# Two causal attentions in a six-block kernel: a new order of scores, transposes and values, copies shared by two engines, output transposes in halves

### What is the reference?

```python
    x = x + _L0_xattn_ref(_layernorm(x, axis=-1), ctx_512, ...)
    x = x + _L0_attn_ref(_layernorm(x, axis=-1), L0_attn_wq, ...)      # first attention
    x = x + _L0_ffn_ref(_layernorm(x, axis=-1), ...)                   # experts
    x = x + _L1_xattn_ref(_layernorm(x, axis=-1), ctx_512, ...)        # second attention
    x = x + _L1_attn_ref(_layernorm(x, axis=-1), ...)                  # retention
    x = x + _L1_ffn_ref(_layernorm(x, axis=-1), ...)
...
    # _L0_attn_ref: 32 query heads of 16, 8 key and value heads
        scores = jnp.einsum('bskgd,btkd->bkgst', q, k) * sm_scale
        scores = jnp.where(causal, scores, jnp.asarray(-jnp.inf, dtype=scores.dtype))
        probs = jax.nn.softmax(scores, axis=-1)
        out = jnp.einsum('bkgst,btkd->bskgd', probs, v)
        out = out.reshape(B, S, D_MODEL)
        return bitlinear(out, wo)
...
    # _L1_xattn_ref: 16 heads of 32, keys and values from the first 64 rows of the context that the mask leaves
        scores = jnp.where(causal, scores, jnp.finfo(scores.dtype).min)
        attn = jax.nn.softmax(scores, axis=-1)
        out = jnp.einsum('bhqk,bhkd->bhqd', attn, vh)
        out = out.transpose(0, 2, 1, 3).reshape(b, sq, H)
        return out @ Wout.T
```

### What does the change do?

In the first attention TensorE now runs all four banks' scores first, then transposes 0, 1, 2, values 0, transposes 3, values 1, 2, 3. The transposes go to banks 5, 6, 4 and 2, so no transposition waits for a bank to be copied. In the second attention both scores come first, then both transposes, then both values. The transposed probabilities of banks 1 and 3 are copied by VectorE, those of 0 and 2 by ScalarE. VectorE's list is: all maxima and subtractions, the copy of bank 1, the division of bank 0, the copy of bank 3 (first attention), the other divisions. ScalarE's list in the second attention puts the copy of bank 0 ahead of the second exponential.

The output transposes come in two halves, in banks 1 and 5. ScalarE copies the first half, VectorE the second, and the projection waits for the second half's copy only ahead of its third product. In the first attention both halves follow the last division; in the second the first half follows bank 0's division.

The fillers change too: in the first attention two ahead of values 0 and of values 3 and three ahead of the output transposes (25 before, 7 after); in the second seven ahead of each bank's transposes, two ahead of values 0, three ahead of each half of the output transposes (21 before, 22 after). No transfer is added, and the other blocks stay as they are. `ak_sb` is now called `akp_sb` and counts the keys and VectorE's copies.

The removed loops stand in the code above; the lines of the diff that matter are:

```diff
+        att_T_bank = (5, 6, 4, 2)
...
-                for i in range(n + 2):
...
+                def exp_bank(m):
+                    act.wait_ge(asub[a], m + 1)
+                    p = att_prob[a][:, m].rearrange("p h t -> p (h t)")
+                    act.activation(p, p, ACT.Exp, scale=exp_scale).then_inc(aexp[a], 1)
+
+                def probT_even_copy(m):
+                    act.wait_ge(at2_ps[a], m + 1)
+                    act.activation(att_probT[a][:, m].rearrange("p j t -> p (j t)"), ps[:, att_T_bank[m], :],
+                                   ACT.Copy).then_inc(at2_sb[a], 1)
+
+                exp_bank(0)
+                if a == 0:
+                    exp_bank(1)
+                    exp_bank(2)
+                    probT_even_copy(0)
+                    exp_bank(3)
+                    probT_even_copy(2)
+                else:
+                    probT_even_copy(0)
+                    exp_bank(1)
+                act.wait_ge(aoT_ps[a], 1)
+                act.activation(att_oT[a][:, 0:2, :].rearrange("p c t -> p (c t)"), ps[:, 1, 0:256], ACT.Copy,
+                               scale=sc_vo if a == 0 else 1.0).then_inc(at2_sb[a], 1)
...
-                for i in range(n + 3):
...
-                dve.wait_ge(aoT_ps[a], 1)
-                oT = att_oT[a].rearrange("p c t -> p (c t)")
+                for i in range(n):
+                    dve.wait_ge(as_ps[a], i + 1)
+                    s = ps[:, (3, 4, 2)[i % 3], :].rearrange("p (h t) -> p h t", h=8)
+                    mx = att_mx[i % 2]
+                    link(dve.tensor_reduce(mx, s, AX.X, ALU.max))
+                    dve.tensor_tensor(att_prob[a][:, i], s, mx.unsqueeze(2).broadcast_to([P, 8, S]),
+                                      ALU.subtract).then_inc(asub[a], 1)
+
+                def probT_odd_copy(m):
+                    dve.wait_ge(at2_ps[a], m + 1)
+                    dve.tensor_copy(att_probT[a][:, m].rearrange("p j t -> p (j t)"),
+                                    ps[:, att_T_bank[m], :]).then_inc(akp_sb[a], 1)
+
+                def divide(m):
+                    dve.wait_ge(ao_ps[a], m + 1)
+                    o = ps[:, 7 if m % 2 == 0 else 0, 0:8 * (hd + 1)].rearrange("p (h e) -> p h e", h=8)
+                    rec = att_rec[m % 2]
+                    link(dve.reciprocal(rec, o[:, :, hd]))
+                    dve.tensor_tensor(outs[m], o[:, :, 0:hd], rec.unsqueeze(2).broadcast_to([P, 8, hd]),
+                                      ALU.mult).then_inc(ao_sb[a], 1)
+
+                probT_odd_copy(1)
+                divide(0)
                 if a == 0:
-                    dve.tensor_scalar(oT, ps[:, 1, :], sc_vo, None, ALU.mult).then_inc(aoT_sb[a], 1)
+                    probT_odd_copy(3)
+                for m in range(1, n):
+                    divide(m)
+                dve.wait_ge(aoT_ps[a], 2)
+                oT = att_oT[a][:, 2:4, :].rearrange("p c t -> p (c t)")
+                if a == 0:
+                    dve.tensor_scalar(oT, ps[:, 5, 0:256], sc_vo, None, ALU.mult).then_inc(aoT_sb[a], 1)
                 else:
-                    dve.tensor_copy(oT, ps[:, 1, :]).then_inc(aoT_sb[a], 1)
+                    dve.tensor_copy(oT, ps[:, 5, 0:256]).then_inc(aoT_sb[a], 1)
...
+                def bank_scores(i):
...
+                    ins.then_inc(as_ps[a], 1)
+
+                def bank_transposes(m):
+                    if a == 1:
+                        keep_clock(7, 1)
+                    pe.wait_ge(aexp[a], m + 1)
+                    for j in range(4):
+                        ins = pe.transpose(ps[:, att_T_bank[m], j * P:(j + 1) * P],
+                                           att_prob[a][:, m, 2 * j:2 * j + 2, :].rearrange("p h t -> p (h t)"), ident)
+                    ins.then_inc(at2_ps[a], 1)
+
+                def bank_values(m):
+                    if m == 0:
+                        pe.wait_ge(av_sb[a], 1)
+                    if m in (0, 3):
+                        keep_clock(2, 1)
+                    if m % 2 == 0:
+                        pe.wait_ge(at2_sb[a], m // 2 + 1)
+                    else:
+                        pe.wait_ge(akp_sb[a], m // 2 + 2)
+                    if m >= 2:
+                        pe.wait_ge(ao_sb[a], m - 1)
+                    w = 2 * (hd + 1)
+                    for j in range(4):
+                        for b in range(B):
+                            ins = pe.matmul(ps[S * b:S * b + S, 7 if m % 2 == 0 else 0, j * w:j * w + w],
+                                            att_probT[a][:, m, j, S * b:S * b + S],
+                                            att_v[a][:, b, j if a == 0 else 4 * m + j].rearrange("p two e -> p (two e)"),
+                                            start=True, stop=True)
+                    ins.then_inc(ao_ps[a], 1)
+
+                def output_transposes(half, banks):
+                    pe.wait_ge(ao_sb[a], banks)
+                    src = att_o[a].rearrange("p (c q) -> p c q", c=C)
+                    for c in range(2):
+                        ins = pe.transpose(ps[:, (1, 5)[half], c * P:(c + 1) * P], src[:, 2 * half + c, :], ident)
+                    ins.then_inc(aoT_ps[a], 1)
+
+                if a == 0:
+                    bank_scores(0)
+                    bank_scores(1)
+                    bank_scores(2)
+                    bank_scores(3)
+                    bank_transposes(0)
+                    bank_transposes(1)
+                    bank_transposes(2)
+                    bank_values(0)
+                    bank_transposes(3)
+                    bank_values(1)
+                    bank_values(2)
+                    bank_values(3)
+                else:
+                    bank_scores(0)
+                    bank_scores(1)
+                    bank_transposes(0)
+                    bank_transposes(1)
+                    bank_values(0)
+                    bank_values(1)
+                keep_clock(3, 3)
+                output_transposes(0, n if a == 0 else 1)
+                if a == 1:
+                    keep_clock(3, 3)
+                output_transposes(1, n)
+                residual(2, ln, True)
+                pe.wait_ge(at2_sb[a], 3 if a == 0 else 2)
                 for c in range(C):
+                    if c == 2:
+                        pe.wait_ge(aoT_sb[a], 1)
                     ins = pe.matmul(ps[:, 2, :], att_oT[a][:, c, :], e_wo[:, c, :], start=False, stop=(c == C - 1))
```

More of the change, by code:

```diff
@@ L282, in build @@
         asum_done, sign_done, wsum_ps, wscale_done = map(sem, ("asum_done", "sign_done", "wsum_ps", "wscale_done"))
-        aq_ps, aq_sb, akv_ps, ak_sb, av_sb, as_ps, asub, aexp, at2_ps, at2_sb, ao_ps, ao_sb, aoT_ps, aoT_sb, ap_ps = (
+        aq_ps, aq_sb, akv_ps, akp_sb, av_sb, as_ps, asub, aexp, at2_ps, at2_sb, ao_ps, ao_sb, aoT_ps, aoT_sb, ap_ps = (
             [sem(f"{n}{i}") for i in range(2)] for n in
-            ("aq_ps", "aq_sb", "akv_ps", "ak_sb", "av_sb", "as_ps", "asub", "aexp", "apt_ps", "apt_sb", "ao_ps", "ao_sb",
+            ("aq_ps", "aq_sb", "akv_ps", "akp_sb", "av_sb", "as_ps", "asub", "aexp", "apt_ps", "apt_sb", "ao_ps", "ao_sb",
              "aoT_ps", "aoT_sb", "aproj_ps"))
@@ L782, in make_k @@
                                                     m32.unsqueeze(2).broadcast_to([P, 4, P]), ALU.mult)
-                    ins.then_inc(ak_sb[a], 1)
+                    ins.then_inc(akp_sb[a], 1)
                 def make_v():
@@ L1328, in attention @@
-                keep_clock(5, 3)
-                pe.wait_ge(ao_sb[a], n)
-                src = att_o[a].rearrange("p (c q) -> p c q", c=C)
-                for c in range(C):
-                    ins = pe.transpose(ps[:, 1, c * P:(c + 1) * P], src[:, c, :], ident)
-                ins.then_inc(aoT_ps[a], 1)
-                residual(2, ln, True)
-                pe.wait_ge(aoT_sb[a], 1)
-                for c in range(C):
+                def bank_scores(i):
+                    if i >= 3:
+                        pe.wait_ge(asub[a], i - 2)
+                    if i == 2:
+                        pe.wait_ge(av_sb[a], 1)
+                    bank = (3, 4, 2)[i % 3]
+                    pe.matmul(ps[:, bank, :], identb[:, :], maskb[:, :, :].rearrange("p h t -> p (h t)"),
+                              start=True, stop=False)
+                    chunks = [i] if a == 0 else [2 * i, 2 * i + 1]
+                    pe.wait_ge(aq_sb[a], chunks[-1] // 2 + (2 if a == 0 else 1))
+                    pe.wait_ge(akp_sb[a], 1)
+                    for m, c in enumerate(chunks):
+                        w = 512 // len(chunks)
+                        heads = range(0, 8) if a == 0 else range(4 * c, 4 * c + 4)
+                        for b in range(B):
+                            ins = pe.matmul(ps[S * b:S * b + S, bank, w * m:w * m + w].rearrange("p (h t) -> p h t", t=S),
+                                            att_qT[a][:, c, S * b:S * b + S],
```

(3 more changed lines are left out.)

55 lines of the change are left out of this document (removed).

### Where does the old version spend its time?

How to read it: one execution, slowest core, us unless ns; L and a number is a source line. 1 busy time by engine, 2 the same in 40 slices (tenths; PEclk the granted TensorE clock), 3 DMA queues, 4 the chain that set the end, 5 groups by cost and what they waited for, 6 DMA issues and landing times.

```text
span 365.8 us, 5114 instructions
## 1 busy us (share of the span) xinstructions
PE 355.6 (97%) x2079; PEld 217.4 (59%) x2079; DVE 145.2 (40%) x319; ACT 91.2 (25%) x181; POOL 35.7 (10%) x72
## 2 busy tenths in 40 slices
PE   7898999999999999999999999999999999999997
PEld 6797677777778565756544443344356545554455
DVE  2128555777552126436103212311356344563131
ACT  1011344556442002311312221221113025130110
POOL 1005000000000010011000000000028310011210
PEclk9999999999999999999999999999999999999999
DMA  7999999900002500025489898899969920000000
GB/s 255 426 419 443 421 422 429 404 20 2 0 2 67 222 0 2 2 63 225 168 349 438 343 418 351 341 406 381 442 243 423 426 101 0 2 0 0 0 0 30
DMA packets 7799, 79.41 MB, mean 217 GB/s; under 512 B 992, under 2 KB 1760, under 8 KB 2912
## 3 DMA queue, kind: packets, MB, share of 16 engines
q1 hardware_dynamic: 7776, 79.09, 52.8%
HBM read 78.82 MB, written 0.26 MB: 216 GB/s over the span
## 4 chain that ended last, share of the span: by engine, by line
PE 88%; DVE 5%; DMA 3%; issue 1%; ACT 1%; SPq 1%; ACTq 0%
PE ps L1395 10%; PE ps L1568 9%; PE ps L1132 8%; PE ps L1155 7%; PE ps L1422 4%; PE ps L1224 4%; PE ps L1499 4%; PE ps L1144 4%; PE ps L1382 4%; PE ps L1441 3%; DMA ra<-in_wq 3%; PE ps L1355 3%; PE ps L1082 2%; PE ps L1337 2%; PE ps L1433 2%; PE ps L1275 2%
## 5 line engine op out<-in xcount | busy, mean ns | idle before, releaser
L1395 PE MATMUL ps<-rd,ra 128*64 128x384 f32 x224 | 38.9, 489 | 0.0
L1155 PEld LDWEIGHTS ps<-rd,ra 128*128 128x128 f32 x256 | 29.9, 192 | 4.4 <-issue 4.1
L1155 PE MATMUL ps<-rd,ra 128*128 128x128 f32 x256 | 31.3, 275 | 0.0
L1132 PE MATMUL ps<-rd 128*128 128x512 f32 x64 | 30.2, 594 | 0.0
L1395 PEld LDWEIGHTS ps<-rd,ra 128*64 128x64 f32 x224 | 15.5, 137 | 24.3 <-issue 24.3
L892 DVE SCALAR_TENSOR_TENSOR ra<-ra,ps 128x192 f32<-128x192 f32 x14 | 5.0, 354 | 61.3 <-ACT ra L567 61.3
L1568 PE MATMUL ps<-rd,xnT 128*128 128x512 f32 x64 | 28.0, 593 | 0.0
L476 ACT ACTIVATE ra<-ps,sv 128x1024 f32<-128x1024 f32 x16 | 17.8, 1114 | 35.1 <-DVE sv L718 35.1
L1033 PE MATMUL ps<-ones 128*128 128x256 bf16 x177 | 24.9, 286 | 1.0 <-POOL ones L397 1.0
L718 DVE TENSOR_REDUCE sv<-ps 128x1 f32<-128x1024 f32 x16 | 19.6, 1222 | 12.5 <-PE ps L1132 12.5
L1033 PEld LDWEIGHTS ps<-ones 128*128 128x128 bf16 x177 | 17.6, 102 | 7.0 <-issue 3.4
(11 more groups left out here) (260 smaller groups left out, 504.7 us busy)
## 6 DMA issues: line engine op xcount, KB each, us to landing
rd<-in_ring SPq DMA_DIRECT2D x7, 2560.0 KB, 8.7
rd<-in_ring SPq DMA_DIRECT2D x7, 2048.0 KB, 9.6
rd<-in_f1gu SPq DMA_DIRECT2D x8, 1024.0 KB, 13.1
rb<-in_wb SPq DMA_DIRECT2D x1, 5120.0 KB, 34.6
ra<-in_e SPq DMA_DIRECT2D x2, 2560.0 KB, 16.6
rb<-in_b SPq DMA_DIRECT2D x1, 5120.0 KB, 21.2
ra<-in_wr SPq DMA_DIRECT2D x4, 1152.0 KB, 16.3
rd<-in_ring SPq DMA_DIRECT2D x2, 2304.0 KB, 14.6
```

The source lines that it names most:

```text
L1132: ins = pe.matmul(ps[:, 2 * (u % 2) + half, :], rows, kvT[:, u % 2, half * 512:half * 512 + 512], start=True, stop=True)
L1155: ins = pe.matmul(ps[:, 6, 0:P], probT_x[u % 2][:, j, :], kvr[:, u % 2, j, :], start=(j == 0), stop=(j == J - 1))
L1395: ins = pe.matmul(ps[CAP * e:CAP * e + CAP, 2 + p % 2, 0:2 * I0].rearrange("p (g n) -> p g n", g=2), moe_xq[q % 2][:, c, CAP * e4:CAP * e4 ...
```

### How long did it take before?

| what | us |
|---|---|
| median of 3 runs | 367.62 |
| lowest and highest | 366.87, 367.95 |
| profiled execution | 367.68 |
| its span, first to last instruction | 365.8 |
| TensorE busy in it | 355.6 |

### Faster or slower?

New time over old: 0.9927, so faster.

The changed kernel takes 364.52 us (median of 20 runs, 363.77 to 366.84) against 367.11 for the kernel before in 20 runs of its own. The ratio is 0.9927, with a 95% interval of 0.9914 to 0.9941: 2.2 to 3.2 us less. The forecast was 2.25 us less, at 365.4.

A forecast was written before the change was run, and what follows sets the result against it. TensorE's order of work was taken to bound the kernel (busy 97% of the span). First attention 2.0 plus second 0.25 made 2.25 us off 367.68, giving 365.43, predicted as 365.4, range 364.4 to 366.5.

The forecast's parts named there:

- The widening: Forecast range stretched from 364.6 to 366.3 out to 364.4 to 366.5 for the spread of a median of few runs.
- First attention: Term for the first attention's new order and fewer fillers: 2.0 us won, bounds 1.5 to 2.4.
- V0: First attention, values step of bank 0 on TensorE: forecast to start at 147.92.
- V1: Values step of bank 1: forecast start 149.01 in the first attention, 283.53 in the second (before 283.83).
- V3: First attention, values step of bank 3: TensorE gets there at 150.51; VectorE's copy and division allow 150.50.
- The new wait: First attention: bank 3's values need bank 3's copy and bank 1's division on VectorE; costs nothing, but no margin.
- Second attention: Term for the second attention: 0.25 us won, bounds from 0.15 lost to 0.6 won.
- T1: Second attention, transposes of bank 1: forecast to start at 282.07 instead of 281.43, 0.64 later.
- the fillers hold it: Second attention: fillers let the output transposes' second half start only at 285.28, though the division would allow 284.99.
- VectorE as the bound: Rival, first attention: VectorE's copies come out of step with TensorE, 0.7 lost; 366.5 with the second attention's lower end; chance 0.12.
- A load that takes the gain back: Rival: the experts wait for a load that doesn't move, so the time stays at 367.6; chance 0.05.
- The clock: Rival: with fewer first-attention fillers the clock falls to 1.2 GHz from the output transposes on; 4.6 more, 370.0; chance 0.07.

The follow-up runs named there:

- the doubled copy: Changed kernel with bank 3's first-attention copy done twice on VectorE: first mask product to the statistics behind the projection 16.56 us, against 15.97; one run.

### Why was the prediction right, point by point?

**What bounds.** Right: TensorE's order sets the time, and what comes off it arrives at the end whole. The experts' 111.42 us didn't move.

**The number.** The measured 364.52 is 0.12 above the lower end of the range. As a gain, 2.59 by medians and 2.94 by stretches, it lies inside the bounds of the terms, 1.35 to 3.0; as a time it lies below their 364.6, since the time before was taken 0.51 too high, from three runs. The widening for just such scatter took it in.

**First attention, 2.0 forecast, 2.18 measured.** Steps are compared from the first mask product (140.77 before, 140.13 after), so 0.64 is added to times of after. V0 at 147.90 was forecast at 147.92, V1 at 149.08 (149.01), V3 at 150.47 (150.51), the output transposes at 151.75 (151.81). The new wait had been called free but without margin: division at 149.68 + 0.64 = 150.32 against 150.44, V3 not held, and one more copy of 0.69 took 0.59. The term that was small is the tail: the residual product takes 0.86 until the projection starts, where I had counted 0.9 to 1.01, and the projection that waits for no copy runs 0.10 shorter (3.60 for 3.70), which I hadn't counted. The experiment with the output in one piece gives these back: 0.25. A likely reason for the 0.10, not tried apart, is that its first stationary operand is now loaded during the residual product (at 152.12, 0.35 ahead of the projection), while before the load started together with the projection.

**Second attention, 0.25 forecast, 0.76 measured: a term mis-sized.** The mechanism stood: T1 0.61 later (0.64 forecast) and V1 a little earlier. The wrong step is "the fillers hold it": I let each three fillers cost 0.43, four steps, and half the transposes 0.27. Three fillers in front of transposes cost 0.34 and 0.32 (281.28 to 281.62, 281.84 to 282.16), without the whole step more that they cost in front of the values' narrow loads (0.31 for two, 0.32 forecast), and half the transposes cost 0.22. So the fillers end just as the division does (281.64 + 0.42 = 282.06, and a signal), and the second half starts at 282.16. Stretch two begins 2.82 earlier after; in times of before the second half starts at 284.98, which is the forecast's 284.99 for the division alone and not its 285.28: 0.30 of the missing 0.51. The kernels with the second exponential first agree: stretch two is 18.75 with these fillers and without. The other 0.21 is the tail: the residual product starts 0.23 behind the second half (0.27 forecast), the projection 0.86 behind that (0.93 in the value taken), and the projection is 0.10 shorter. The upper bound for this term, 0.6, left that last one out and was too low.

**Rivals.** VectorE as the bound: refuted at its size, but one copy away, as the doubled copy shows. A load that takes the gain back: refuted by the equal experts. The clock: refuted for the recorded execution of the change; shown to be real by the kernels without fillers, in the second attention alone, where the forecast had looked for it in the first. There stretch two is 0.94 and 1.32 longer, not 4.6, since the clock was back before the projection. (The 2.25 us from which that rival was to decide are 0.6 of the projection, not half of it.) The page "TensorE: Matmul & The Clock Gate" of the Trainium skill, section "What's actually happening", says that activity is what lifts the throttle; the trace agrees, as 1.00 became 0.50 behind 1.29 us of idle and returned while TensorE was busy again.

Fillers do not rule a fall out either. Some runs of after (2 of 20) had a mean clock of 0.995 and were the slowest of it, and so had 2 of the 54 runs of the kernel before that ran beside the experiments (370.15 and 370.09, the slowest). Where in those the clock fell was not recorded and stays open.

### What carries over to other kernels?

Fillers and order are one question: a filler in front of a step that waits anyway costs nothing, and a new order gains nothing while fillers stand in the freed places; here the output transposes came 0.91 earlier by the fillers alone, 0.05 later by the order alone, and 1.93 earlier by both. Before work is shared between engines, step through whether the shared engine's result was waited for at all: the copies on VectorE brought nothing, while the place of one exponential in ScalarE's list was worth 0.62. Price a filler by what follows it. And before a gap is filled to keep the clock, see whether it can be closed: here putting the exponential first, which shortens the gap from 1.29 to 0.68 where no fillers stand, brought 0.62 and in the four runs made needed no filler.

### What did the runs show of the hardware that was not expected?

The clock fell in one kernel and held in another whose only differences in the second attention are the gap ahead of T1 (1.29 against 0.68 us, the first gap 0.94 in both) and what follows from it, and the mean clock was lower in 6 of 12 runs of the former, in none of 4 of the latter. A third kernel, with fillers but none at the transposes, had the gaps of the former, and 5 of its 6 runs a lower mean clock. In both recordings it fell behind the gap of 1.29; where it fell in the other runs was not recorded, and half the runs of the first kernel kept it. So with such gaps the clock can fall, and does not always. Fillers of 256 columns cost 0.107 to 0.113 each in front of transposes (three in 0.32 and 0.34), and about one step more in front of products whose stationary operand has 64 columns (two in 0.31). The eight records of a projection take 3.60 when they run on directly from the product before and 3.70 when they start from a wait.
